# Four-layer graph network: x v beside a column of ones in layer 0, x_h Wn beside the source weights in layer 1, and a new order of the stages

### What is the reference?

```
# layer 0
A = exp(8*tanh((x@q)@(x@k).T / sqrt(128) / 8)) * adj;  A = A / A.sum(-1)
out = A @ x @ v
# layer 1
x_h = elu(x @ Wi + bi);  a_src, a_tgt = x_h @ We[:H], x_h @ We[H:]
e = sigmoid(a_tgt[i] + a_src[j] + be) * (adj + 0.005*(adj == 0))
recv = elu(concat(e @ x_h, x_h * e.sum(-1)) @ Wn + bn)
out = concat(recv, x_h) @ Wm + bm
# layer 2: Chebyshev basis (1, L, 2LL-1) of the adjacency, relu
# layer 3: gated recurrent unit over the graph, 5 steps
```

### What was edited?

Layer 0. `stage_query` on PE also makes x v: for each tile three float32r matmuls of 128 columns, with parts of x^T as weights and v as what moves. ACT copies it into xv, a tile of 129 columns whose last column is set to ones once at the start. `mix` becomes 16 float32 matmuls of 129 columns, with 128 x 128 blocks of E as weights and xv moving, half into psA and half into psB; its last column is the row sum. `out0`, `sums0` on PE, ACT's copy after `mix` and POOL's `edge_sums` of layer 0 go. DVE takes the reciprocals from the 129th columns, two instructions in place of one.

Layer 1. `gates` multiplies H by Wn's upper half with a_src's weights as 129th column: four float32 matmuls of 129 columns, tile 3 first and into psB, the other three into psA. ACT copies tile 3 and then the rest to U. A new stage `edges` on PE waits for the first of these copies and makes a_tgt into psB. `agg` multiplies the projected x_h by E and leaves the sum open; `self` adds to it. `turn_xh`, `recv`, and the split after `agg` on ACT and DVE go. DVE takes src_bias from U, after both copies.

```diff
+                for t in range(TILES):
+                    c = slice(t * P, (t + 1) * P)
+                    last = three_pass(psA[s][:, t * D:(t + 1) * D], xT_hi[s][:, c], xT_lo[s][:, c], v_hi[:, :], v_lo[:, :])
+                last.then_inc(product[s], 1)
...
-                for t in range(TILES):
-                    last = nc.tensor.matmul(psA[s][:, :], xin[s][:, t, :], E[s][:, t, :], start=(t == 0), stop=(t == TILES - 1))
-                last.then_inc(product[s], 1)
...
-                    last = nc.tensor.matmul(psA[s][:, t * D:(t + 1) * D], U[s][:, t * P:(t + 1) * P], v_sb[:, :], start=True, stop=True)
...
-                    last = nc.tensor.matmul(psB[s][:, t:t + 1], S[s][:, 0, t * P:(t + 1) * P], ones[:, 0:1], start=True, stop=True)
+                for n in range(TILES):
+                    dst = mixed((psA, psB)[n // 2][s])[:, n % 2, :]
+                    for t in range(TILES):
+                        last = nc.tensor.matmul(dst, E[s][:, t, n * P:(n + 1) * P], xv[s][:, t, :], start=(t == 0), stop=(t == TILES - 1))
                 last.then_inc(product[s], 1)
...
-                    last = nc.tensor.matmul(psB[s][:, t:t + 1], H[s][:, t * P:(t + 1) * P], We_sb[:, 0:1], start=True, stop=True)
+                t = TILES - 1
+                nc.tensor.matmul(psB[s][:, 0:DS], H[s][:, t * P:(t + 1) * P], Wn1s[:, :], start=True, stop=True).then_inc(product[s], 1)
+                for t in range(TILES - 1):
+                    last = nc.tensor.matmul(w_tiles(psA[s])[:, t, :], H[s][:, t * P:(t + 1) * P], Wn1s[:, :], start=True, stop=True)
                 last.then_inc(product[s], 1)
-                nc.tensor.matmul(psA[s][:, :], tgt_rows[:, :], H[s][:, :], start=True, stop=True).then_inc(product[s], 1)
-
-            def stage_turn_xh(s, r):
-                pe.wait_ge(vector_done[s], VECTORS * r + VECTOR["src_bias"])
-                transpose_tiles(psB[s], lambda t: H[s][:, t * P:(t + 1) * P]).then_inc(turned[s], 1)
+
+            def stage_edges(s, r):
+                pe.wait_ge(copied[s], COPIES * r + COPIED["w_last"])
+                nc.tensor.matmul(psB[s][:, :], tgt_rows[:, :], H[s][:, :], start=True, stop=True).then_inc(product[s], 1)
...
-                three_pass(psA[s][:, :], Wn_hi[:, :], Wn_lo[:, :], gT_hi[s][:, :], gT_lo[s][:, :], stop=False)
```

More of the change, by code:

```diff
@@ L41 @@
 SCHEDULE = [
[L42 to L67, removed]
@@ L95 @@
[L95 to L108, removed]
+    ("x0", 9.81, 8.54, 8.09, 41.84),
@@ new lines @@
+    ("query", 11.2, 10.84, 8.15, 66.48),
+    ("scores01", 9.65, 9.51, 9.12, 21.5),
+    ("scores23", 16.81, 8.5, 13.48, 0),
+    ("mix", 10.23, 10.41, 69.89, 38.14),
+    ("sums0", 0.75, 66.07, 0, 0.2),
+    ("spread0", 6.27, 7.75, 2.3, 2.88),
+    ("norm0", 0, 4.41, 45.38, 2.85),
+    ("x1", 10.68, 11.69, 15.44, 7.71),
+    ("xh", 11.44, 12.03, 14.02, 5.8),
+    ("gates", 1.33, 11.6, 8.5, 13.46),
+    ("edges", 7.64, 10.83, 13.65, 12.73),
+    ("agg", 7.09, 88.76, 27.52, 29.52),
+    ("sums1", 6.09, 5.06, 7.78, 3.79),
@@ new lines @@
+    ("self", 7.67, 7.79, 8.86, 25.71),
+    ("out1", 9.19, 11.73, 11.77, 39.46),
+    ("spread1", 57.88, 18.56, 6.88, 32.43),
+    ("norm1", 25.26, 15.43, 3.64, 13.36),
+    ("x2", 14.85, 4.98, 14.34, 34.47),
+    ("cheb01", 19.99, 5.9, 18.61, 7.95),
+    ("cheb23", 136.19, 58.8, 80.43, 46.95),
+    ("lap1", 5.2, 16.38, 0.68, 15.14),
+    ("lap_lo", 13.59, 59.68, 0.87, 45.44),
+    ("lap2", 0.92, 45.53, 20.38, 24.42),
+    ("spread2", 12.69, 15.6, 24.55, 40.65),
+    ("norm2", 19.33, 14.15, 61.1, 6.07),
@@ L150 @@
 XT_HIS = len(XT_HI)
-GT = {"query": 1, "agg": 2, **{f"m{k}": 3 + k for k in range(STEPS)}}
+GT = {"query": 1, **{f"m{k}": 2 + k for k in range(STEPS)}}
+COPIED = {"xv": 1, "w_last": 2, "w": 3, "x3": 4}
 NH = {"x3": 1, **{f"h{k}": 2 + k for k in range(STEPS - 1)}}
 PRODUCT = {name: n + 1 for n, name in enumerate(
-    ["query", "mix", "out0", "sums0", "xh", "src", "tgt", "agg", "sums1", "recv", "out1"]
+    ["query", "xv", "mix", "xh", "w_last", "w", "tgt", "sums1", "recv", "out1"]
     + [f"{name}{k}" for k in range(STEPS) for name in ("m", "r", "z", "hv")])}
@@ L490, in stage_scores23 @@
                 scores(s, r, (2, 3))
-            def stage_mix(s, r):
-                act.wait_ge(product[s], PRODUCTS * r + PRODUCT["mix"])
-                nc.scalar.copy(U[s][:, :], psA[s][:, :]).then_inc(copied[s], 1)
             def stage_x1(s, r):
@@ L1095, in rounds @@
                 stages = {"x0": stage_x0, "query": stage_query, "scores01": stage_scores01, "scores23": stage_scores23,
-                          "mix": stage_mix, "out0": stage_out0, "sums0": stage_sums0, "x1": stage_x1, "xh": stage_xh, "gates": stage_gates,
-                          "turn_xh": stage_turn_xh, "agg": stage_agg, "sums1": stage_sums1, "recv": stage_recv, "self": stage_self, "out1": stage_out1, "x2": stage_x2,
+                          "mix": stage_mix, "x1": stage_x1, "xh": stage_xh, "gates": stage_gates,
+                          "edges": stage_edges, "agg": stage_agg, "sums1": stage_sums1, "self": stage_self, "out1": stage_out1, "x2": stage_x2,
                           "cheb01": stage_cheb01, "cheb23": stage_cheb23,
```

190 lines of the change are left out of this document (99 added, 91 removed).

### What does the profiler show before the change?

One profiled execution on the slowest core, in us unless ns is written; L12 is line 12 of the kernel. 1 busy time (PEld: TensorE's weight loads), 2 busy tenths in 40 slices (PEclk: granted clock), 3 DMA queues, 4 the chain that ended last, 5 costly groups with the idle time before them and its releaser, 6 DMA issues.

```text
span 2061.5 us, 26864 instructions
## 1 busy us (share of the span) xinstructions
PE 1890.6 (92%) x8891; PEld 1402.4 (68%) x8891; DVE 1394.7 (68%) x3053; ACT 1376.7 (67%) x2689; POOL 1060.6 (51%) x1069
## 2 busy tenths in 40 slices
PE   3998999899998999989999899998999889999897
PEld 2667776777667776577765777667776677766775
DVE  6775677756777566765667656676567765677666
ACT  1766677576675777657676677766667667686666
POOL 2653457444574445734457344663446634575344
PEclk9999999999999999999999999999999999999999
DMA  2000001000000000000000000000001000000000
GB/s 68 21 1 1 1 6 37 1 1 1 12 31 1 1 1 14 30 1 0 1 17 26 1 1 1 20 23 1 1 2 40 3 1 1 2 21 1 1 0 22
DMA packets 13514, 21.31 MB, mean 10 GB/s; under 512 B 2720, under 2 KB 5024, under 8 KB 13216
## 3 DMA queue, kind: packets, MB, share of 16 engines
q1 hardware_dynamic: 10768, 18.68, 2.7%
q10 hardware_dynamic: 2576, 0.53, 0.1%
HBM read 10.82 MB, written 8.39 MB: 9 GB/s over the span
## 4 chain that ended last, share of the span: by engine, by line
PE 73%; DVE 10%; issue 7%; ACT 7%; POOL 2%; DMA 0%; ACTq 0%; POOLq 0%; SPq 0%; DVEq 0%
PE psA L1057 8%; PE psA L1058 7%; PE psA L1087 6%; PE psA L940 5%; PE psA L879 5%; PE psB L884 5%; PE psB L886 5%; PE psB L885 5%; PE psA L978 4%; PE psA L884 3%; PE psA L885 3%; PE psA L886 3%; PE psB L1079 2%; PE psB L1080 2%; PE psB L1081 2%
## 5 line engine op out<-in xcount | busy, mean ns | idle before, releaser
L425 POOL TENSOR_TENSOR S<-S,H 128x512 f32<-128x512 f32 x160 | 222.5, 1391 | 425.9 <-ACT S L570 425.9
L1057 PE MATMUL psA<-adjT_hi,nh_hi 128*128 128x512 f32 x640 | 270.8, 423 | 20.1 <-ACT H L556 20.1
L420 POOL TENSOR_TENSOR xT_lo<-H,xT_hi 128x512 fp32r<-128x512 f32 x160 | 216.0, 1356 | 133.0 <-ACT H L556 66.9
L466 ACT ACTIVATE X<-X,shift,rstd 128x128 f32<-128x128 f32 x512 | 210.2, 487 | 86.9 <-POOL shift L390 86.9
L1058 PE MATMUL psA<-adjT_hi,nh_lo 128*128 128x512 f32 x640 | 262.2, 410 | 0.0
L378 POOL TENSOR_TENSOR S<-E 128x1024 f32<-128x1024 f32 x64 | 151.4, 2366 | 148.5 <-DVE E L705 82.0
L675 DVE TENSOR_TENSOR gT_lo<-psA,gT_hi 128x512 fp32r<-128x512 f32 x192 | 130.6, 684 | 108.7 <-ACT gT_hi L560 108.7
L839 DVE SCALAR_TENSOR_TENSOR E<-E 128x512 f32<-128x512 f32 x160 | 145.3, 908 | 79.0 <-ACT E L574 78.1
L568 ACT ACTIVATE E<-psB,z_bias 128x512 f32<-128x512 f32 x160 | 110.1, 688 | 97.1 <-PE psB L1081 97.1
L675 DVE TENSOR_TENSOR nh_lo<-psA,nh_hi 128x512 fp32r<-128x512 f32 x128 | 88.1, 689 | 116.8 <-ACT nh_hi L583 116.8
L1087 PE MATMUL psA<-E,u5T 128*128 128x512 f32 x320 | 166.7, 603 | 0.0
(11 more groups left out here) (222 smaller groups left out, 5351.7 us busy)
## 6 DMA issues: line engine op xcount, KB each, us to landing
xin<-in_x SPq DMA_DIRECT2D x32, 256.0 KB, 3.0
out<-X SPq DMA_DIRECT2D x32, 256.0 KB, 2.0
E<-in_adj SPq DMA_DIRECT2D x1, 1024.0 KB, 5.8
E<-in_L_gnn_w_w SPq DMA_DIRECT2D x3, 128.0 KB, 6.3
E<-in_L_gnn_weight SPq DMA_DIRECT2D x1, 192.0 KB, 5.3
E<-in_L_gnn_u_w SPq DMA_DIRECT2D x2, 64.0 KB, 5.9
Wm_sb<-in_L_gnn_Wm ACTq DMA_DIRECT2D x1, 128.0 KB, 5.7
E<-in_L_gnn_q SPq DMA_DIRECT2D x1, 64.0 KB, 5.6
```

What stands on the lines that cost most here:

```text
L420: nc.gpsimd.tensor_tensor(xT_lo[s][:, :], H[s][:, :], xT_hi[s][:, :].bitcast(F32), ALU.subtract).then_inc(pool_done[s], 1)
L425: nc.gpsimd.tensor_tensor(kept[s], kept[s], H[s][:, :], ALU.mult).then_inc(pool_done[s], 1)
L466: last = nc.scalar.activation(X[s][:, t, :], X[s][:, t, :], ACT.Identity, scale=rstd[s][:, t:t + 1], bias=shift[s][:, t:t + 1])
L1057: nc.tensor.matmul(psA[s][:, :], hi, adjT_hi[:, m, :], start=(m == 0), stop=False)
```

### How long did it take before?

| | us |
|---|---|
| median of 3 runs | 2062.34 (2060.62 to 2065.53) |
| profiled execution, device time | 2063.35 |
| its span, first to last instruction | 2061.5 |
| PE busy | 1890.6, 92% |
| DVE busy | 1394.7, 68% |
| ACT busy | 1376.7, 67% |
| POOL busy | 1060.6, 51% |

### What was expected?

PE, busy 92% of the span, was taken to bound the kernel: 39.7 us less PE work, less 20.8 us given back over 8 rounds by stops, clock and layer 3, made -18.9 us, so 2044 us, range 2017 to 2085.

### Faster or slower?

Faster: a run takes 1.2% less time than it did.

The changed kernel took 2038.55 us (median of 4 runs, 2034.88 to 2039.59), the kernel before 2062.65 us (4 runs, 2060.62 to 2065.53). The ratio is 0.988, with a 95% interval of 0.986 to 0.990. The forecast was 2044, with a range of 2017 to 2085. The profiled execution took 2039.13 us, 24.2 less than that of before, where the sum said 18.9 less.

A forecast was written before the change was run, and what follows sets the result against it.

The forecast's parts named there:

- the sum: Whole kernel: -39.7 us of PE work plus 8 rounds of (2.3 + 1.0 - 0.7) gives -18.9 us.
- The price of x v: Twelve added float32r matmuls of 128 columns a slot on PE: 0.11 us each, 1.32 in all.
- The rival that priced it like float32: Narrow float32r matmuls of x v cost 0.222 us each, 43 us more in all: 2087, slower; chance 0.15.
- The price of mix: Sixteen float32 matmuls of 129 columns a slot at 0.222 us: 3.55 in place of 3.43, so +0.12.
- The walk: New queues followed from the end of mix.3 towards the Laplacian: PE stops sum to 10.5 us a round, against 8.2 before.
- the loss of 2.3 a round: From mix.3 to the Laplacian, the new order's PE stops give back 2.3 us a round.
- The clock: Between mix.3 and agg.0 PE's low clock lasts longer: 1 us more a round, between 0 and 5.
- the rival by which the low clock lasts through agg: Clock drops between mix.3 and agg.0, stays down through agg.0 and agg.1: 5 us a round, 2077, slower; chance 0.13.
- Layer 3: m0.1 waited 1.25 us for its copy; uh0.0 now stands ahead of it and covers 0.7 a round.
- The gated unit and the boundary: GRU steps keep enough cover, so nothing is charged; the 3.4 us stop behind the Laplacian and the loop boundary stay.
- The whole saving arrives: Rival: stops stay at 8.2 us a round as POOL no longer stretches DVE, all 39.7 us saved: 2024; chance 0.25.

The follow-up runs named there:

- e6_dve_boundary: Changed kernel with DVE's parts of m4.3 and rh4.2 moved from the next round's head to this round's end, ahead of DVE's loop boundary: 2022.33 us, ratio 0.982.
- e2_xv_one_pass: Changed kernel with only the first of three passes of x v, eight narrow matmuls a slot gone: 2022.08 us, ratio 0.982 to the kernel before.
- e1_old_order: The changed computation in the stage order of the kernel before, out0 and recv left out, edges in turn_xh's place: 2175.1 us, ratio 1.058.
- e9_src_on_act: Changed kernel with m4.3, r4.2, x1.0 earlier on DVE, norm0.2 earlier on ACT, and src_bias made by ACT instead of DVE: 2018.08 us, ratio 0.979.

### Why was the prediction right, point by point?

- *The price of x v* held. The forecast took 0.11 us for a narrow float32r matmul, between 0.09 and 0.222; the timeline shows 0.112. The rival that priced it like float32 is wrong. The estimate of 0.97 us for twelve, worked out from the Trainium skill's "TensorE: Matmul & The Clock Gate", section "Back-to-back issue gap", was too low: twelve at 0.112 are 1.34.
- *The price of mix* held: 1.79 a bank is 0.224 for a float32 matmul of 129 columns, against 0.222 taken. PE's busy time fell by 33.9 us, which the prediction asked to be 30 or more.
- *The walk* from mix.3 to the Laplacian named the right places. It had stops of 1.9 (xh.0), 1.45 (edges.1), 0.8 (self.3) and 2.0 (cheb01.0); measured were 1.64, 0.99, 0.78 and 1.71. It had agg.0 at 13.45 us; it starts at 834.37 - 820.42 = 13.95. At gates.1 it had 0.45 for a measured 0.82, stops of 0.65 to 0.7 at x1.3 and edges.0 did not come, and it missed the 0.90 at sums1.0, where PE waits for POOL. Ten stops of 8.2 us idle, with 0.25 for each, make 10.7, against 10.5 walked and 8.2 in the old order. So the loss of 2.3 a round was 2.5. That the sum fits so well is luck: the four large stops were sized 3 to 46% too long. Ahead of agg.0 the walk had 6.65 us of stops, and there were four of 3.9 idle, 4.9 with their 0.25; behind agg.0 it had 3.85, and there were six of 4.3, 5.8 with theirs. agg.0 starts only 0.5 later than walked because 1.9 us of low clock, which the walk left out, stand in the place of the stops that did not come.
- *The clock* between mix.3 and agg.0 is low, but hardly lower than in the old order. Two stretches of the changed kernel, PE busy 10.07 of 14.00 us in the first, and agg.0 in the second:

```profile
820.40:834.40 14.00, 10.07 (x44) 6.99 (x43) 10.77 (x28) 10.18 (x23) 7.48 (x10) 0.88 0.19 60
834.40:838.40 4.00, 4.00 (x12) 2.00 (x11) 3.96 (x5) 2.31 (x5) 3.04 (x2) 1.00 0.00 0
```

  The clock is 0.88 there and full at agg.0, where the old order had 0.93 and 0.82. By these figures it costs 0.12 x 14.00 = 1.7 us in the new order and 0.07 x 12.40 + 0.18 x 4.30 = 1.6 in the old one. By the distances, xh.1, gates.0 and x1.3 take 3.89 us for prices of 1.95, and the old order's xh.2 and agg.0 take 5.66 for 4.13: 1.9 against 1.5. So of the 1 us a round that was charged 0.1 to 0.4 came, and the rival by which the low clock lasts through agg is wrong. PE was expected at work for 6.8 us of this stretch and was busy for 10.07.
- *Layer 3* fell by 0.69 at m0.1 (1.25 to 0.56), as charged.
- *The gated unit and the boundary* were the step that failed, although the forecast came right. "In the steps of the GRU the distances between a stage and its consumer stay over what their chains need ..., so nothing is charged" looked at chains within a round, but not at which side of the boundary each engine has its part. That hid the stop of 2.19 us at rh4.2. PE waits 13.7 us in all there, and `e6_dve_boundary`, where the stop is gone and the clock is higher, is 18 us faster. That the stop behind the Laplacian "and the loop boundary stay" was right for the first (3.4 and 3.3 us) and wrong for the second: PE's idle at the boundaries was 2.7 to 3.3 us and is 1.1 to 2.3. Here too errors of opposite sign cancel: a stop of 2.2 a round that was not charged, against 1.4 at the boundary, most of the 1 us charged for the clock, and the first stretch (below). The sum came out only 5 us too high.
- *The whole saving arrives* was wrong in its own form: stops rose, and `e2_xv_one_pass` shows half of a saving lost at once. Its premise was wrong as well: with half of POOL's edge sums gone DVE is stretched more, not less.
- What no step asked is how much the order itself is worth. The same computation costs 2175.1 us in the old order, with edges where turn_xh was, and 2038.55 in the new one (ratios 1.058 and 0.988). I priced the order as a loss of 2.3 us a round against the old one, and took for granted that it was a choice among equals; in the old one the removal makes the kernel 117 us slower than before. The sum was right, since it walked the order that was there, but its split into a gain by the computation and a loss by the order is not what happened.

The first stretch gained 5.6 us where its prices give 3.3 (4.0 of moved work less 0.7 that x v and mix add over out0 and sums0 of three slots). Of the 2.3 between them 2.1 can be found. Two stops that the new order doesn't have make 1.4: 0.9 of idle (46.68 less 45.78) and 0.25 for each. The clock makes 0.7: behind this round's boundary the kernel before has 0.50, but 1.00 in its round from 1547.83, where the same stretch takes 43.79 us and not 46.68, so the low clock cost 2.9; the changed kernel, at 0.63 for six us, loses 2.2. One round is a sample: the round of the kernel before that the prediction read is 252.9 us long, the one from 1547.83 is 249.3.

### What carries over to other kernels?

When stages are removed from queues with a fixed order, price what each of them covered, for the stage behind it may become the wait: here the kernel became 117 us slower, three times the 39.7 us of PE work that it saved, though a part of that may come from where a new stage was put. When stages move near a loop boundary, list for each pair of producer and consumer on which side of its own engine's boundary each one stands; a jump took 1.1 to 3.3 us of PE in the kernels before and after and 2.3 and 1.7 of DVE in the two timelines above, and it is free only where nobody waits behind it. A stop that ends a chain of layer norms did not go away in the orders tried: of 1.64 us at xh.0 and 1.71 at cheb01.0, moving a stage saved nothing that a measurement could tell, and only both moves at xh.0 brought 0.5% in one comparison, lost again beside the boundary's repair.

### What did the runs show of the hardware?

A small instruction of DVE can be held for as long as one of GpSimd runs. src_bias has 128 x 4 elements. By its form, min, median and max in ns, first after, where it reads U in SBUF:

```profile
L746 DVE TENSOR_SCALAR src_bias<-U,be_sb x32: 216/618/1942, 89.3 to 1845.2; 128x4 f32<-128x4 f32 x32
```

Then before, where it reads PSUM:

```profile
L740 DVE TENSOR_SCALAR src_bias<-psB,be_sb x32: 189/207/215, 89.9 to 1868.7; 128x4 f32<-128x4 f32 x32
```

One of the long ones of the changed kernel, beside POOL's addition (two timelines):

```profile
834.12 1.94 DVE L746 TENSOR_SCALAR src_bias<-U,be_sb 128x4 f32<-128x4 f32 x1
833.69 2.35 POOL L389 TENSOR_TENSOR S<-E 128x1024 f32<-128x1024 f32 x1 [3.63 <-DVE E L753]
```

They end at 836.06 and 836.04. So it is every time: of the 32 in the changed kernel 16 are long, 1.0 to 1.9 us, and each ends 0.02 to 0.03 us behind an instruction of POOL that was running; the other 16 start before POOL's addition and take 0.22. In the kernel before, 24 of the 32 run inside POOL's addition as well, with their input in PSUM, and take 0.20 to 0.21.

The update L841 of the gated unit (128 x 512, two operands of SBUF) has a median of 1.14 us and a minimum of 0.68; at 1012.40 it takes 1.80 while POOL runs xT_lo from 1012.36 to 1013.65.

DVE's additional 77 us are the sum of such longer instructions: the update L841 36.4, the mask products of layer 1 25.2, src_bias 21.2 and L845 of the gated unit 15.4, less 22 for the split after agg that is gone. `e1_old_order` has the same instructions in the old order, and DVE is busy 1396.3 us there, nearly as in the kernel before. There the update has a median of 0.70 again and the mask products take 79.9 in place of 124.9, so these follow the order. src_bias does not: it takes 36.9 us there, against 6.5 before the change and 27.7 after. Its growth comes with the computation, which reads it from SBUF.

The Trainium skill says in "GPSIMD Engine Reference", section "1. Specifications", that GpSimd's SBUF interfaces are shared with VectorE, with contention for instructions of VectorE that have two SBUF inputs or run in a mode with two ports. The traces agree for L841, and src_bias is held as well; in which mode it runs they don't show.

What stays open: whether these holdings cost anything at the end. `e9_src_on_act` took one of them away (32 instructions, mean 0.86 us) and gained nothing that could be told.
